# Layer 0's projection: split q and k for all blocks on chip, stacked scratch layout, stacks in one transfer

## The edit

`rh` and `rl` get a buffer for each of the eight blocks. The weights come in four transfers in place of twelve, are split in three pieces (two of q columns, one of k and v columns), and the order of SyncE's loads is another. GpSimd's add writes q and k with the dimension ahead of the head, in two instructions a block; k is handled ahead of q. The scratch tensors hold the three parts of the stack as it will be read, so each block is sent with nine transfers in place of four, one part of each twice; a stack is read with one transfer of 48 partitions in place of three of 16. The first half's stacks are read after block 4's sends, in place of block 3's.

```diff
-        rh = sb("rh", [P, 2, QK], F32R)
-        rl = sb("rl", [P, 2, QK], F32R)
+        rh = sb("rh", [P, TB, QK], F32R)
+        rl = sb("rl", [P, TB, QK], F32R)
...
-        parts = ((0, D, -DH0 ** -0.5, 2), (D, QK, 1.0, 3))
+        parts = ((D, QK, 1.0, 3), (0, D, -DH0 ** -0.5, 2))
+        W_PIECES = ((slice(0, 2), 0, D), (slice(2, 4), 0, D), (slice(0, 4), D, NW))
...
-                for b in range(3):
-                    load_x(b)
+                load_x(0)
                 sp.dma_start(ident[:, :], io["ident"]).then_inc(ident_loaded, 16)
-                for k in range(KT):
-                    for w, c0, c1 in (("Wq", 0, D), ("Wk", D, QK), ("Wv", QK, NW)):
-                        sp.dma_start(raw[:, k, c0:c1], io[f"L0_attn_{w}"][k * P:(k + 1) * P, :]).then_inc(w_loaded[k], 16)
+                sp.dma_start(raw[:, 0:2, 0:D], w["Wq"][:, 0:2, :]).then_inc(w_loaded[0], 16)
+                load_x(1)
+                sp.dma_start(raw[:, 2:4, 0:D], w["Wq"][:, 2:4, :]).then_inc(w_loaded[1], 16)
+                sp.dma_start(raw[:, :, D:QK], w["Wk"]).then_inc(w_loaded[2], 16)
+                sp.dma_start(raw[:, :, QK:NW], w["Wv"]).then_inc(w_loaded[2], 16)
+                load_x(2)
...
+                def load_half(h):
+                    toks = slice(h * HALF, (h + 1) * HALF)
+                    sp.wait_ge(k_sent[h], 16 * 3 * 4)
+                    if h == 0:
+                        sp.wait_ge(filled, 2)
+                    sp.dma_start(k_stack[0:3 * DH0, :, toks].bitcast(F32),
+                                 k_scr.rearrange("(r g) t -> r g t", g=KV)[:, :, toks]).then_inc(stacked[h], 16)
+                    sp.wait_ge(q_sent[h][0], 16 * 3 * 4)
+                    load_stack(sp, q_first[:, h, :, :], q_scr[0], h, stacked[h])
+
                 for b in range(TB):
-                    i, toks = b % 2, slice(b * P, (b + 1) * P)
-                    sp.wait_ge(rot_lo, 2 * (b + 1))
-                    for part, r in ((0, rh), (1, rl)):
-                        sp.dma_start(k_scr[part, :, toks], r[:, i, D:QK].bitcast(F32)).then_inc(sent[i], 16)
-                        sp.dma_start(q_scr[part, :, toks].rearrange("(m p) t -> p m t", p=P),
-                                     r[:, i, 0:D].bitcast(F32).rearrange("p (m t) -> p m t", t=P)).then_inc(sent[i], 16)
-                    if b % 4 == 3:
-                        half, toks = b // 4, slice(b // 4 * HALF, (b // 4 + 1) * HALF)
-                        for j in range(2):
-                            sp.wait_ge(sent[j], 128 * (half + 1))
...
-                        load_stack(sp, k_stack[:, :, toks], k_scr[:, :, toks], 0, KV, (0, 0, 1), stacked[half])
-                        load_stack(sp, q_first[:, half, :, :], q_scr[:, :, toks], 0, GH, (0, 1, 0), stacked[half])
+                    h, toks = b // 4, slice(b * P, (b + 1) * P)
+                    sp.wait_ge(rot_lo, 2 * b + 1)
+                    for n, r in enumerate((rh, rh, rl)):
+                        sp.dma_start(k_scr[n * P:(n + 1) * P, toks], r[:, b, D:QK].bitcast(F32)).then_inc(k_sent[h], 16)
+                    sp.wait_ge(rot_lo, 2 * b + 2)
+                    for i in range(2):
+                        rows = slice(i * 64, (i + 1) * 64)
+                        for n, r in enumerate((rh, rl, rh)):
+                            sp.dma_start(q_scr.rearrange("(m s) (n r) t -> s n r m t", s=2, n=3)[i, n, :, :, toks],
+                                         r[rows, b, 0:D].bitcast(F32).rearrange("p (m t) -> p m t", t=P)).then_inc(q_sent[h][i], 16)
+                    if b == 4:
+                        load_half(0)
+                load_half(1)
+                for h in range(2):
+                    for i in range(2):
+                        sp.wait_ge(q_sent[h][i], 16 * 3 * 4)
...
-                    pool.tensor_tensor(rot[:, b % 2, :], direct[:, b % 2, :], swapped[:, b % 2, :], ALU.add).then_inc(rotated, 1)
+                    of_k = lambda t, order: t[:, b % 2, D:QK].rearrange(f"p ({order}) -> p g i", g=KV)
+                    of_q = lambda t, order: t[:, b % 2, 0:D].rearrange(f"p ({order}) -> p g j i", g=KV, j=GH)
+                    pool.tensor_tensor(of_k(rot, "i g"), of_k(direct, "g i"), of_k(swapped, "g i"), ALU.add).then_inc(rotated, 1)
+                    pool.tensor_tensor(of_q(rot, "g i j"), of_q(direct, "g j i"), of_q(swapped, "g j i"), ALU.add).then_inc(rotated, 1)
...
-                        if b >= 2:
-                            act.wait_ge(sent[b % 2], 64 * (b // 2))
...
-                        if b == 0:
-                            pe.wait_ge(w_split, KT)
-                        for c0, c1 in ((0, D), (D, NW)):
+                        for n, (c0, c1) in enumerate(((0, D), (D, NW))):
+                            if b == 0:
+                                pe.wait_ge(w_split, n + 2)
...
-def load_stack(sp, stack, scr, g0, g1, parts, sem):
+def load_stack(sp, stack, scr, h, sem):
 
-    for n, part in enumerate(parts):
-        sp.dma_start(stack[n * DH0:(n + 1) * DH0, :, :].bitcast(F32),
-                     scr[part, g0 * DH0:g1 * DH0, :].rearrange("(g i) t -> i g t", i=DH0)).then_inc(sem, 16)
+    sp.dma_start(stack[0:3 * DH0, :, :].bitcast(F32),
+                 scr.rearrange("(r j) t -> r j t", j=GH)[:, :, h * HALF:(h + 1) * HALF]).then_inc(sem, 16)
...
-        q_scr = nc.dram_tensor("q_parts", (2, D, T), F32).ap()
-        k_scr = nc.dram_tensor("k_parts", (2, P, T), F32).ap()
+        q_scr = nc.dram_tensor("q_parts", (KV, 3 * GH * DH0, T), F32).ap()
+        k_scr = nc.dram_tensor("k_parts", (3 * P, T), F32).ap()
```

More of the change, by code:

```diff
@@ L255, in project_layer0 @@
         rot = sb("rot", [P, 2, QK])
-        rh = sb("rh", [P, 2, QK], F32R)
-        rl = sb("rl", [P, 2, QK], F32R)
+        rh = sb("rh", [P, TB, QK], F32R)
+        rl = sb("rl", [P, TB, QK], F32R)
         ident_loaded, turn_loaded, mask_loaded = core.sem("p0_ident_loaded"), core.sem("p0_turn_loaded"), core.sem("p0_mask_loaded")
         x_loaded = [core.sem(f"p0_x_loaded{b}") for b in range(TB)]
-        w_loaded = [core.sem(f"p0_w_loaded{k}") for k in range(KT)]
+        w_loaded = [core.sem(f"p0_w_loaded{i}") for i in range(3)]
         w_hi, w_split = core.sem("p0_w_hi"), core.sem("p0_w_split")
@@ L268, in project_layer0 @@
         rot_turned, rot_hi, rot_lo = core.sem("p0_rot_turned"), core.sem("p0_rot_hi"), core.sem("p0_rot_lo")
-        sent = [core.sem(f"p0_sent{i}") for i in range(2)]
+        k_sent = [core.sem(f"p0_k_sent{h}") for h in range(2)]
+        q_sent = [[core.sem(f"p0_q_sent{h}_{i}") for i in range(2)] for h in range(2)]
         filled = core.sem("p0_filled")
-        parts = ((0, D, -DH0 ** -0.5, 2), (D, QK, 1.0, 3))
+        parts = ((D, QK, 1.0, 3), (0, D, -DH0 ** -0.5, 2))
+        W_PIECES = ((slice(0, 2), 0, D), (slice(2, 4), 0, D), (slice(0, 4), D, NW))
         with nc.Block() as block:
@@ L278, in _ @@
                 load_x = lambda b: sp.dma_start(x[:, b, :], src[b]).then_inc(x_loaded[b], 16)
-                for b in range(3):
-                    load_x(b)
+                w = {n: io[f"L0_attn_{n}"].rearrange("(k p) n -> p k n", p=P) for n in ("Wq", "Wk", "Wv")}
+                load_x(0)
                 sp.dma_start(ident[:, :], io["ident"]).then_inc(ident_loaded, 16)
-                for k in range(KT):
-                    for w, c0, c1 in (("Wq", 0, D), ("Wk", D, QK), ("Wv", QK, NW)):
-                        sp.dma_start(raw[:, k, c0:c1], io[f"L0_attn_{w}"][k * P:(k + 1) * P, :]).then_inc(w_loaded[k], 16)
+                sp.dma_start(raw[:, 0:2, 0:D], w["Wq"][:, 0:2, :]).then_inc(w_loaded[0], 16)
[4 more added lines that the diff above has]
+                load_x(2)
                 sp.dma_start(turn[:, :, :, :].rearrange("p b s i -> p (b s i)"), io["turn"]).then_inc(turn_loaded, 16)
@@ L288, in _ @@
                 sp.dma_start(mask[:, :], io["mask"]).then_inc(mask_loaded, 16)
-                for b in range(TB):
-                    i, toks = b % 2, slice(b * P, (b + 1) * P)
-                    sp.wait_ge(rot_lo, 2 * (b + 1))
-                    for part, r in ((0, rh), (1, rl)):
-                        sp.dma_start(k_scr[part, :, toks], r[:, i, D:QK].bitcast(F32)).then_inc(sent[i], 16)
-                        sp.dma_start(q_scr[part, :, toks].rearrange("(m p) t -> p m t", p=P),
-                                     r[:, i, 0:D].bitcast(F32).rearrange("p (m t) -> p m t", t=P)).then_inc(sent[i], 16)
-                    if b % 4 == 3:
-                        half, toks = b // 4, slice(b // 4 * HALF, (b // 4 + 1) * HALF)
-                        for j in range(2):
-                            sp.wait_ge(sent[j], 128 * (half + 1))
-                        if half == 0:
-                            sp.wait_ge(filled, 2)
-                        load_stack(sp, k_stack[:, :, toks], k_scr[:, :, toks], 0, KV, (0, 0, 1), stacked[half])
-                        load_stack(sp, q_first[:, half, :, :], q_scr[:, :, toks], 0, GH, (0, 1, 0), stacked[half])
```

(34 more changed lines are left out.)

## The computation

```python
x = layernorm(resid)
q = (x @ Wq).reshape(B, T, 32, 16).transpose(0, 2, 1, 3)
k = (x @ Wk).reshape(B, T, 8, 16).transpose(0, 2, 1, 3)
v = (x @ Wv).reshape(B, T, 8, 16).transpose(0, 2, 1, 3)
q = q * cos + rotate_half(q) * sin
k = k * cos + rotate_half(k) * sin
att = einsum('bhgqd,bhkd->bhgqk', q.reshape(B, 8, 4, T, 16), k) / sqrt(16)
probs = softmax(where(causal, att, -inf))
ctx = einsum('bhgqk,bhkd->bhgqd', probs, v)
out = ctx @ Wo
```

## Where the time went without the edit

| | before |
|---|---|
| time, median of 3 runs (us) | 1809.22 (1807.01 to 1809.25) |
| profiled execution: its time, its span (us) | 1804.6, 1802.9 |
| mean granted TensorE clock | 0.959 |
| TensorE matmul busy | 1641.5 us (91%) |
| VectorE, ScalarE, GpSimd busy | 58%, 45%, 37% |
| DMA, HBM read and written | 50.80 MB, 11.69 MB |

### One profiled run, no edit

The page is one execution under the profiler, slowest core; times in us unless marked ns, Lnnn a source line. Parts: engine busy times, 40 slices in busy tenths (PEclk is TensorE's granted clock), DMA queues, the critical chain, the costliest instruction groups (busy, mean ns, idle before and its releaser), DMA issues. The chain is left out here.

```text
span 1802.9 us, 28195 instructions
## 1 busy us (share of the span) xinstructions
PE 1641.5 (91%) x8886; PEld 1302.9 (72%) x8886; DVE 1047.7 (58%) x2355; ACT 804.3 (45%) x1811; POOL 664.5 (37%) x649
## 2 busy tenths in 40 slices
PE   6599999867999847999999999999999999999876
PEld 5455565456888636888888888888878888888765
DVE  5477777294665564545645646546555455555584
ACT  4157777643222224534544444444444354345443
POOL 4313121343333223533542542533433444344342
PEclk9789999988999969999999999999999999999988
DMA  4822120022112030001000000010010000000011
GB/s 142 146 40 39 21 31 9 24 84 83 35 53 60 17 102 30 25 7 30 23 6 29 23 12 23 23 35 6 21 31 6 23 29 12 17 12 13 1 47 47
DMA packets 72543, 63.74 MB, mean 35 GB/s; under 512 B 7203, under 2 KB 54177, under 8 KB 72460
## 3 DMA queue, kind: packets, MB, share of 16 engines
q1 hardware_dynamic: 72478, 62.93, 13.6%
HBM read 50.80 MB, written 11.69 MB: 35 GB/s over the span
## 5 line engine op out<-in xcount | busy, mean ns | idle before, releaser
L1079 POOL TENSOR_TENSOR a_probs<-a_probs,a_rinv 128x128 f32<-128x128 f32 (+7 forms) x256 | 285.6, 1147 | 598.2 <-DVE a_rinv L1271 598.2
L1288 DVE TENSOR_TENSOR a_pt_l<-bank,a_pt_h 128x256 fp32r<-128x256 f32 (+1 forms) x448 | 220.0, 499 | 387.9 <-ACT a_pt_h L1190 381.8
L1190 ACT ACTIVATE a_pt_h<-bank 128x256 fp32r<-128x256 f32 (+1 forms) x448 | 199.2, 445 | 538.3 <-PE bank L1428 537.1
L1232 DVE CUSTOM_DVE_ANT_0 a_probs<-slot,mask 128x1024 f32<-128x1024 f32 (+7 forms) x256 | 192.0, 753 | 57.5 <-PE slot L223 54.1
L1428 PE MATMUL bank<-ident,a_probs 128*128 128x128 f32 x1152 | 205.2, 278 | 15.6 <-DVE a_pt_l L1288 8.4
L727 DVE CUSTOM_DVE_ANT_0 a_junk<-slot,mask 128x128 f32<-128x128 f32 (+7 forms) x256 | 181.1, 752 | 65.0 <-PE slot L751 63.8
L1153 ACT ACTIVATE a_probs<-a_probs,a_low 128x1024 f32<-128x1024 f32 (+7 forms) x256 | 197.8, 777 | 19.2 <-DVE a_low L1232 15.9
L711 ACT ACTIVATE a_pt<-bank 128x512 f32<-128x512 f32 (+3 forms) x384 | 161.4, 499 | 57.2 <-PE bank L778 54.4
L1428 PEld LDWEIGHTS bank<-ident,a_probs 128*128 128x128 f32 x1152 | 142.9, 141 | 56.2 <-DVE a_pt_l L1288 23.5
L223 PE MATMUL bank<-a_pt_h,a_vh 128*128 128x256 f32 (+1 forms) x448 | 178.4, 398 | 0.0
L223 PE MATMUL slot<-a_kh,a_qh 128*128 128x512 f32 (+3 forms) x384 | 133.7, 348 | 12.8 <-DVE a_vt L1244 5.5
(11 more groups left out here) (309 smaller groups left out, 3616.8 us busy)
## 6 DMA issues: line engine op xcount, KB each, us to landing
wq_raw<-in_L_attn_w_q SPq DMA_DIRECT2D x32, 256.0 KB, 5.9
a_wo_raw<-in_L_attn_w_o SPq DMA_DIRECT2D x32, 256.0 KB
f_raw<-in_L_ffn_qweight_gu SPq DMA_DIRECT2D x80, 64.0 KB, 2.2
a_q_stack<-q_parts SPq DMA_DIRECT2D x30, 128.0 KB
f_raw<-in_L_ffn_qweight_down SPq DMA_DIRECT2D x10, 256.0 KB, 3.6
q_first<-q_parts SPq DMA_DIRECT2D x18, 128.0 KB, 9.0
acc<-in_L_attn_resid SPq DMA_DIRECT2D x8, 256.0 KB, 5.3
q_parts<-p_rh SPq DMA_DIRECT2D x8, 256.0 KB, 2.3
```

The lines of the kernel that those rows point to most:

```text
L1079: pool.tensor_tensor(block_of(u, b), block_of(u, b), rinv[:, u % NB, b:b + 1].to_broadcast([P, width(u, b)]), ALU.mult).then_inc(norm_done, 1)
L1190: act.activation(pt_h[:, n % 4, c:HALF], tbank[n % 2][:, c:HALF], ACT.Copy).then_inc(pt_hi, 1)
L1232: dve.tensor_tensor_reduce(block_of(u, b), slot_of(n)[:, 0:w], mask[:, T - w:T], 1.0, 3e38, ALU.add, ALU.min, low[:, i, b:b + 1]).then_inc ...
L1288: dve.tensor_tensor(pt_l[:, n % 4, c:HALF], tbank[n % 2][:, c:HALF], pt_h[:, n % 4, c:HALF].bitcast(F32), ALU.subtract).then_inc(pt_lo, 1)
```

## Expected

TensorE was taken to bound the projection until 58 us, buffers and transfers its tail; -1.2 - 6.5 + 2 - 2.9 - 1 = -9.6 us gave 1799.6 us, range 1794 to 1806.

## Timing with the edit

Change in run time: +0.42%.

The kernel became slower: 1815.67 us median (1813.62 to 1818.51) against 1809.22 (1807.01 to 1809.53), a ratio of 1.0042 with a 95% interval of 1.003 to 1.0054. The medians lie 6.45 us apart, and 0.42% is about 7.6 us; 9.6 us less were forecast. The profiled execution of the kernel after spans 1816.5 us and lies at the upper end of its runs, while the profiled one of the kernel before (1804.6 us) is faster than all seven timed with it. The loss is therefore read at a point of the trace, the start of layer 0's closing stage (its first x load): 353.62 us before, 361.45 after, 7.83 us later.

What follows compares the result with a forecast made beforehand.

Steps and rivals of the forecast that it cites:

- nine sends a block take back about 2 us by their issue: Projection's tail: nine sends a block instead of four, with half as many bytes more, cost about 2 us by their issue.
- The buffers: Projection's tail: with eight buffers for rh and rl, ScalarE's 6.48 us wait for block 4's rows goes, -6.5 us.
- The start: Projection's start: three column-sorted weight pieces let TensorE begin about 1.2 us earlier, if later x loads cost nothing.
- The stacks in one transfer of 48 partitions: Attention's start: removes most of the 2.88 us stack wait and 1.37 us row-minimum wait, -2.9 and -1 us.
- The strongest way to the other side: Projection's second half: 1.3 MB extra on busy transfer engines costs 6.4 us, kernel ends near 1813 us; chance of slower 0.06.

## Afterwards

### Why the prediction was wrong

The main cause: the change made SyncE's own list of issues the path. The first scores of attention start when SyncE reaches the barrier at the end of the projection's stage, 1.1 to 1.8 us after its last issue in all seven kernels measured. The change asks it for nine sends a block in place of four, and six of them, the q sends of 64 partitions, take 0.62 us of issue each. A block of sends then takes 5.6 to 5.8 us, and 6.6 to 7.5 us in the four blocks that have one issue of 1.75 to 2.50 us, while a block is computed in 4.7 us on average. SyncE falls further behind, hardly waits for data again (2.3 us in 52), starts the eighth block's sends 14.14 us after the start of that block's k split (0.28 us in the first block), and reaches the second half's stack loads at 83.90 us, 18.5 us after the last split (65.35). The first scores came at 86.96 us in place of 76.99, although the stacks that they need had landed by 73.4 us. An estimate from these rows: about 6 of the 14 us are the ordinary price of the issues against the pace of compute, 1.4 us the first half's two stack loads, and about 6 us the four long issues, whose reason is not shown.

With the same sends and bytes, but three of the nine issued by ScalarE, the first scores came at 79.43 us; with q sent as 128 partitions, six sends a block and the same bytes, at 77.66 us. The time fell from 1815.67 to 1810.98 and 1807.48 us; against the kernel before on the same chip, that is from 1.0042 to 1.0013 and 0.9989, about the time of before.

Point by point:

- The step that failed: "nine sends a block take back about 2 us by their issue". How the 2 us were worked out is not said; five more issues at 0.43 us, the price of a whole q part in the kernel before, on one block alone would give them. Measured, half a part costs 0.62 us, and the sum to hold against the pace of compute was a whole block's: at least 5.6 to 5.8 against 4.7 us, block after block. Sending each part once, four sends a block, with the other changes kept but for the stacks, which are read in three transfers again, brought the first scores from 86.96 to 75.10 us: the nine sends cost 11.9 us there in place of 2. Of these 9.3 us went with the bytes unchanged (six sends, q as 128 partitions), and 7.5 us with a second issuer alone.
- The buffers: the mechanism was right, the term mis-sized. Eight buffers alone, on the kernel before, took the 6.48 us wait away and brought the first scores 3.15 us earlier (73.84), and the time to 0.9985 of before (0.9974 to 0.9996). The rest stayed with the sends, which queue behind the first half's stack loads: one issue stood 5.07 us.
- The start: splitting the weights in three pieces in place of four is worth 1.1 us, near the 1.2 forecast, but the loads' order takes that back and more. Block 2's x came behind the weights, VectorE stood 2.73 us for it, and the first product came 0.62 us later than before, not 1.2 us earlier. With the three x loads put back ahead of the weights it came at 15.35 us, against 17.09 after and 16.47 before.
- The stacks in one transfer of 48 partitions: the wait for the second half's stack went from 2.88 to 2.40 us, not to nearly nothing, and it was shorter, 0.55 us, in the kernel of six sends, which reads the q stacks in three transfers of 16. The wait for the transfer of row minima did go (1.37 us before, none after); with those three transfers it was back, 1.42 us. From the first scores to the first exponentials 13.75 us went by in place of 15.86. The other kernels bear this out: 13.55 and 13.66 us with one transfer for each stack, 14.25 with one for k and three for q, 15.48 and 15.99 with three for each. Of 3.9 us forecast for both, 2.1 came.
- The strongest way to the other side, 1813 us, named the extra bytes: 6.4 us more at a full rate near 204 GB/s. The time came out near it, but the bytes were the smaller part: sending each part once, with 128 partitions, brought the first scores from 77.66 to 75.10 us, so copies cost 2.56 us there. That run takes two issues a block away with the bytes, and reads k's stacks in three transfers, so how much of the 2.56 us is bytes alone stays open. Nor is the rate at a full share one number: with sends on two issuers 159 GB/s went with a share of 1.01 and 271 with 1.12.

The balance at the first scores: 9.97 us late, of which 2.1 us came back until the first exponentials; 7.83 us were left where attention ends, and about 7.6 us in the time by the ratio (6.45 between the medians).

No run shows a gain of the rest of the change over the eight buffers: with these alone the time was 0.9985 of before and layer 0's closing stage, behind attention, started at 349.80 us; with the rest kept and four sends a block it was 0.9989 (0.9978 to 1.0001), and 351.79 us. Which of the other parts (order of loads, k ahead of q, rotated order, first half's stacks behind block 4) cost or gave what was not tried one by one, but for the x loads.

The Trainium skill, in "DMA: Bandwidth & Descriptors", section "Issuing engines are not separate DMA queues", says that issuing from several engines saves only the time that the sequencer needs to start a transfer, usually small beside the transfer. The trace agrees with the first half: moving three sends to ScalarE, with the same bytes, took 7.5 us off the start. The second half misleads here: 0.62 us beside 2.4 us to landing is small for one send, but landings overlap and issues of one queue do not.

The Trainium skill, in "DMA: Bandwidth & Descriptors", section "Rules for kernel authors", advises one transfer of 128 partitions instead of two over disjoint halves. The run with q sent as 128 partitions agrees, with 9.3 us at the first scores.

### What to carry to other kernels

Give the queue of an issuing engine a row of its own in the sum: number of issues times the measured price of that very shape, per block, held against the time in which compute delivers a block. When a change trades fewer waits for more transfers, the issuer may become the bound although the data that the next stage needs has landed. Here whole-width sends gave back 9.3 us, and a second issuer 7.5 us at the price of that engine's time (the last split came 3.4 us later). Look also at what stands ahead of a barrier: the second half's stack loads stood there although the first scores do not need them; issuing them behind the barrier was not tried. A buffer that frees the compute side is worth no more than what the side behind it can drain (here 3.15 of 6.48 us).

### What the runs showed of the hardware that was not expected

The price of an issue followed neither the bytes nor the partitions alone. Sends of q with 128 partitions and 256 KB mostly took 0.43 to 0.58 us, sends with 64 partitions and 128 KB 0.62 us, and a stack load of 48 partitions and 768 KB 0.63 us. But stack loads of q with 16 partitions and 128 KB took 0.43 us in the kernel before and 0.59 us in the kernel of six sends, and for these loads only the order of rows in the scratch differs. So the access pattern in DRAM has a part in it; which property sets the price was not tried.

Sends of 64 partitions also moved less for their busy share: between 38 and 48 us 170 GB/s at a share of 0.65, against 216 GB/s at 0.72 with 128 partitions and the other order of rows.

The wider stack loads were not quick: 768 KB of k over 48 partitions landed 8.6 to 8.8 us after their issue.
